# A graph propagation kernel: the ring for the adjacency loads cut into eight 512 KB slots, with mirrored blocks loaded by column halves

## What was changed

- The ring has eight slots of 512 KB instead of four of 1 MB. Its size in bytes is the same.
- A mirrored block is loaded by column halves: 512 rows by 256 columns, so a row of it is 1 KB instead of 2 KB. Each half feeds one pair of transposes and is released by that pair. The order for an off-diagonal unit becomes mirrored half 0, natural half 0, mirrored half 1, natural half 1; it was both mirrored halves, then both natural ones.
- The load of x is issued ahead of unit (0, 2) in the middle of the step, no longer ahead of the last block.
- The store of a batch moves from ScalarE to SyncE's queue and one step on: in step b, batch b-3 is stored ahead of the second mirrored half of unit (0, 1), the ninth load of the step.
- The set of units whose `s_store` has two places is the same three, written as a set.

```diff
-W_SLOTS = 4
+W_SLOTS = 8
@@
     for u, (I, J) in enumerate(UNITS):
-        if I != J:
-            out.append((J, I, u, True))
-        out.append((I, J, u, False))
+        for h in range(2):
+            if I != J:
+                out.append((u, I, J, h, True))
+            out.append((u, I, J, h, False))
@@
-X_LOAD_AT = LOAD_OF[0, 0]
+X_LOAD_AT, STORE_LOAD_AT = LOAD_OF[(*UNITS[5], 0, True)], LOAD_OF[(*UNITS[3], 1, True)]
@@
-        w_ring = sbuf("w_ring", [P, W_SLOTS, KB, SB])
+        w_ring = sbuf("w_ring", [P, W_SLOTS, 2 * SB])
@@
+            def store(q):
+                sp.wait_ge(normed, q + 1)
+                sp.dma_start(node_rows(out[bass.ds(q, 1), :, :]), res[:, :, :]).then_inc(out_stored, 16)
...
+                    if m == STORE_LOAD_AT and has(b, 3):
+                        store(b - 3)
+                    if m == X_LOAD_AT and has(b, 1):
+                        if has(b, 2):
+                            sp.wait_ge(x_added, b - 1)
+                        load_x(b, parity)
+                    if has(batch_before, 0):
+                        if mirror_before:
+                            sp.wait_ge(mirrored, batch_before * NP + 2 * unit_before + half_before + 1)
+                        else:
+                            sp.wait_ge(summed, batch_before * NC + KB * unit_before + 2 * half_before + 2)
+                    slot = w_ring[:, m % W_SLOTS, :]
+                    if is_mirror:
+                        sp.dma_start(slot.rearrange("p (r c) -> p r c", r=KB),
+                                     node_rows(adj[bass.ds(b, 1), J * SB:(J + 1) * SB, I * SB + 2 * P * h:I * SB + 2 * P * (h + 1)]))\
+                            .then_inc(w_landed[m % W_SLOTS], 16)
+                    else:
+                        first = I * SB + 2 * P * h
+                        sp.dma_start(slot.rearrange("p (r c) -> p r c", r=2),
+                                     node_rows(adj[bass.ds(b, 1), first:first + 2 * P, J * SB:(J + 1) * SB]))\
+                            .then_inc(w_landed[m % W_SLOTS], 16)
...
             all_steps(step)
+            store(B - 3)
@@
-                            if n == STORE_AT and has(b, 2):
-                                store(q)
@@
                 for c in (2 * m, 2 * m + 1):
                     _, I, J, k, col0, _ = CHUNKS[c]
-                    load = LOAD_OF[J, I]
+                    if I != J and k % 2 == 0:
+                        pe.wait_ge(*landed(b, LOAD_OF[I, J, k // 2, True]))
                     for j in range(col0 // P, KB):
-                        if k == 0 and j % 2 == 0:
-                            pe.wait_ge(w_landed[load % W_SLOTS][j // 2], 16 * (b * (NL // W_SLOTS) + load // W_SLOTS + 1))
...
+                        if I == J and k == 0 and j % 2 == 0:
+                            pe.wait_ge(*landed(b, LOAD_OF[I, J, j // 2, False]))
```

More of the change, by code:

```diff
@@ L49 @@
 UNITS = [(2, 2), (1, 1), (3, 3), (0, 1), (2, 3), (0, 2), (1, 3), (0, 3), (1, 2), (0, 0)]
-DOUBLED = 3
+DOUBLED = {(1, 1), (2, 2), (3, 3)}
 def both(*units):
@@ L90, in places @@
         for parity in range(2):
-            if parity == 1 and u >= DOUBLED:
+            if parity == 1 and (I, J) not in DOUBLED:
                 s_at[1, I, J, k] = s_at[0, I, J, k]
@@ L113 @@
 NL = len(LOADS)
-LOAD_OF = {(row, col): m for m, (row, col, _, _) in enumerate(LOADS)}
+LOAD_OF = {load[1:]: m for m, load in enumerate(LOADS)}
 assert NL % W_SLOTS == 0
@@ L259 @@
 RESIDUAL_AT, CENTRE_AT, NORMALISE_AT = 5, 9, 16
-SQUARE_AT, ROOT_AT, STORE_AT = 8, 11, 15
+SQUARE_AT, ROOT_AT = 8, 11
 END_TILED = [g for g, (_, tiles) in enumerate(END_GROUPS) if tiles]
@@ L362, in propagate @@
         square_of = y_t[:, :, :].rearrange("p s (t c) -> p (s t) c", c=C)
-        end_res, end_square = (w_ring[:, i, 0:2, :].rearrange("p k (t c) -> p (k t) c", c=C) for i in range(2))
+        end_res, end_square = (w_ring[:, i, :].rearrange("p (t c) -> p t c", c=C) for i in range(2))
         y = psum("y", [P, 2, SB])
@@ L369, in propagate @@
         turned = psum("turned", [P, BACK_BANKS, SB])
-        w_landed = [[sem(f"w_landed{i}_{h}") for h in range(2)] for i in range(W_SLOTS)]
+        w_landed = [sem(f"w_landed{i}") for i in range(W_SLOTS)]
         x_landed = [sem(f"x_landed{i}") for i in range(2)]
@@ L483, in end_piece, with landed, w_blocks, w_mirror @@
             return row_halves(end_tile(n)[:, 0:width]), half_blocks(end_banks(g)[:, :, at:at + width // 2])
-        def w_blocks(m, row_block, first, end):
-            return w_ring[:, m % W_SLOTS, row_block, P * first:P * end]
+        def landed(b, m):
+            return w_landed[m % W_SLOTS], 16 * (b * (NL // W_SLOTS) + m // W_SLOTS + 1)
+        def w_blocks(I, J, k, first):
+            at = SB * (k % 2)
+            return w_ring[:, LOAD_OF[I, J, k // 2, False] % W_SLOTS, at + P * first:at + SB]
+        def w_mirror(I, J, j, k):
+            if I == J:
+                return w_ring[:, LOAD_OF[I, J, j // 2, False] % W_SLOTS, SB * (j % 2) + P * k:SB * (j % 2) + P * k + P]
+            at = SB // 2 * j + P * (k % 2)
+            return w_ring[:, LOAD_OF[I, J, k // 2, True] % W_SLOTS, at:at + P]
         def half_of_u(i):
@@ L544, in step @@
                     return
-                for m, (row, col, u, _) in enumerate(LOADS):
-                    before = (m - W_SLOTS) % NL
+                for m, (u, I, J, h, is_mirror) in enumerate(LOADS):
+                    unit_before, _, _, half_before, mirror_before = LOADS[(m - W_SLOTS) % NL]
                     batch_before = b if m >= W_SLOTS else b - 1
[L548 to L568, removed]
@@ L669, in add_mirror @@
                 _, I, J, k, col0, _ = CHUNKS[c]
-                m = LOAD_OF[I, J]
                 if c % 2 == 0:
                     dve.wait_ge(mirrored, b * NP + c // 2 + 1)
-                    dve.wait_ge(w_landed[m % W_SLOTS][k // 2], 16 * (b * (NL // W_SLOTS) + m // W_SLOTS + 1))
+                    dve.wait_ge(*landed(b, LOAD_OF[I, J, k // 2, False]))
                 chunk = mirrored_chunk(parity, c)
-                dve.tensor_tensor(chunk, chunk, row_halves(w_blocks(m, k, col0 // P, KB)), ALU.add).then_inc(summed, 1)
+                dve.tensor_tensor(chunk, chunk, row_halves(w_blocks(I, J, k, col0 // P)), ALU.add).then_inc(summed, 1)
             def times_a(b, parity, c):
@@ L683, in times_a @@
                 if k == 0:
-                    read = b - (1 if u >= DOUBLED else 2)
+                    read = b - (2 if (I, J) in DOUBLED else 1)
                     if due(count := read * NB + UNIT_DONE[I, J]):
@@ L1038, in turn_pair @@
                 what, n, step_before = ring_before("pair", m)
-                register = not isinstance(b, int)
-                waited = False
                 if what == "y":
@@ L1043, in turn_pair @@
                         pe.wait_ge(y_scaled, b - 1)
-                        waited = True
                 elif due(count := (b - step_before) * NC + 2 * n + 2):
                     pe.wait_ge(s_ready, count)
-                    waited = True
                 banks = pair_banks(ring_pair(parity, "pair", m))
@@ L1050, in turn_pair @@
                     _, I, J, k, col0, _ = CHUNKS[c]
-                    load = LOAD_OF[J, I]
+                    if I != J and k % 2 == 0:
+                        pe.wait_ge(*landed(b, LOAD_OF[I, J, k // 2, True]))
                     for j in range(col0 // P, KB):
-                        if k == 0 and j % 2 == 0:
-                            pe.wait_ge(w_landed[load % W_SLOTS][j // 2], 16 * (b * (NL // W_SLOTS) + load // W_SLOTS + 1))
[L1055 to L1058, removed]
+                        if I == J and k == 0 and j % 2 == 0:
+                            pe.wait_ge(*landed(b, LOAD_OF[I, J, j // 2, False]))
                         at = chunk_at(c) + H * j - col0 // 2
                         for h in range(2):
-                            last = pe.transpose(banks[:, h, at:at + H], w_ring[row_half(h), load % W_SLOTS, j, P * k:P * k + P],
+                            last = pe.transpose(banks[:, h, at:at + H], w_mirror(I, J, j, k)[row_half(h), :],
                                                 ident[row_half(h), row_half(h)])
```

## The computation

```python
Ws = 0.5 * (W + jnp.swapaxes(W, -1, -2))        # W = adj, 8 x 2048 x 2048
A = jax.nn.sigmoid(U @ U.T)                     # U 2048 x 16
K = Ws * A[None, :, :]
deg = jnp.maximum(K.sum(axis=-1), EPS)
d = jax.lax.rsqrt(deg)
K = K * d[:, :, None] * d[:, None, :]
y = w_scale * jnp.einsum('bnm,bmc->bnc', K, x)
x = _layernorm(x + y, axis=-1)
```

## The kernel as it stood

| What | Value |
| --- | --- |
| median of 3 runs | 528.16 us (526.02 to 535.95) |
| profiled execution | 532.02 us, span 530.2 us |
| busy TensorE / VectorE / ScalarE / GpSimd | 456.5 / 409.9 / 345.5 / 338.3 us |
| SyncE's queue | 88736 packets, 138.69 MB, 76.8% of 16 DMA engines' span |
| ScalarE's queue (mostly the stores of `res`, 256 B packets) | 16176 packets, 4.06 MB, 3.4% of 16 DMA engines' span |
| issue to landing, median | blocks 7.4 us, x 6.7 us, store of `res` 15.1 us |
| x loads issued in two successive steps | at 285.36 and 343.06 us, so a step is 57.7 us |

### Its profile

One profiled execution on the slowest core, in us unless ns is written; L12 is line 12 of the kernel. 1 busy time (PEld: TensorE's weight loads), 2 busy tenths in 40 slices (PEclk: granted clock), 3 DMA queues, 4 the chain that ended last, 5 costly groups with the idle time before them and its releaser, 6 DMA issues.

```text
span 530.2 us, 14922 instructions
## 1 busy us (share of the span) xinstructions
PE 456.5 (86%) x5680; PEld 242.9 (46%) x5680; DVE 409.9 (77%) x772; ACT 345.5 (65%) x965; POOL 338.3 (64%) x323
## 2 busy tenths in 40 slices
PE   4777689999998799979998899979998899989992
PEld 3434345455454454445454454445444454445540
DVE  4697769778998399878997699869997599854533
ACT  3587748766777558757776757865876567866321
POOL 1288727874788457993878657884699457972110
PEclk9999999999999799999999999999999899989997
DMA  8899978989699968999699968998799968950020
GB/s 266 267 333 380 279 264 292 364 275 351 222 327 329 328 203 267 354 299 373 209 319 322 366 239 273 381 320 299 260 325 330 336 200 284 384 136 1 2 60 21
DMA packets 104983, 143.71 MB, mean 271 GB/s; under 512 B 39376, under 2 KB 39376, under 8 KB 104912
## 3 DMA queue, kind: packets, MB, share of 16 engines
q1 hardware_dynamic: 88736, 138.69, 76.8%
q10 hardware_dynamic: 16176, 4.06, 3.4%
HBM read 138.54 MB, written 4.19 MB: 269 GB/s over the span
## 4 chain that ended last, share of the span: by engine, by line
PE 55%; DMA 24%; ACT 6%; DVE 6%; issue 5%; SPq 4%; DVEq 0%; ACTq 0%
PE y L1142 25%; DMA w_ring<-in_adj_dram 24%; PE mirror L1061 10%; PE y L1156 8%; PE turned L1115 6%; SPq L566 4%; DVE mirror L675 2%; ACT summed_row L876 2%; ACT back L902 1%; PE turned L1074 1%; PE y L1029 1%; ACT y_t L908 1%; DVE x_scaled L719 1%; PE mirror L1134 1%; ACT a_store L883 1%
## 5 line engine op out<-in xcount | busy, mean ns | idle before, releaser
L644 POOL TENSOR_TENSOR colacc<-colacc,s_store 128x512 f32<-128x512 f32 (+2 forms) x232 | 265.3, 1144 | 58.5 <-DVE s_store L691 30.2
L675 DVE TENSOR_TENSOR mirror<-mirror,w_ring 128x512 f32<-128x512 f32 (+1 forms) x320 | 180.9, 611 | 61.0 <-PE mirror L1061 39.7
L1142 PE MATMUL y<-s_store,x_scaled 128*64 128x512 f32 (+3 forms) x640 | 203.9, 559 | 4.1 <-DVE x_scaled L719 4.0
L691 DVE TENSOR_TENSOR s_store<-mirror,a_store 128x512 f32<-128x512 f32 (+1 forms) x320 | 179.2, 602 | 21.6 <-PE y L1142 20.2
L902 ACT ACTIVATE back<-turned 128x512 f32<-128x512 f32 x210 | 116.9, 595 | 111.0 <-PE turned L1115 72.0
L876 ACT ACTIVATE summed_row<-s_store 128x512 uint8<-128x512 f32 (+1 forms) x320 | 176.9, 564 | 0.0
L1156 PE MATMUL y<-back,x_scaled 128*64 128x512 f32 (+3 forms) x504 | 162.3, 535 | 0.0
L1061 PEld LDWEIGHTS mirror<-ident,w_ring 64*128 64x128 f32 x2176 | 89.9, 150 | 144.9 <-issue 62.9
L1061 PE MATMUL mirror<-ident,w_ring 64*128 64x64 f32 x2176 | 114.4, 243 | 38.7 <-DMA w_ring<-in_adj_dram 34.2
L1115 PE MATMUL turned<-ident,s_store 64*128 64x64 f32 x1680 | 74.5, 228 | 12.4 <-ACT back L902 12.4
L1142 PEld LDWEIGHTS y<-s_store,x_scaled 128*64 128x64 f32 x640 | 54.8, 140 | 62.8 <-issue 49.0
(11 more groups left out here) (73 smaller groups left out, 212.3 us busy)
## 6 DMA issues: line engine op xcount, KB each, us to landing
w_ring<-in_adj_dram SPq DMA_DIRECT2D x256, 512.0 KB, 7.4
x_in<-in_x_dram SPq DMA_DIRECT2D x8, 512.0 KB, 6.7
out_dram<-res ACTq DMA_DIRECT2D x7, 512.0 KB, 15.1
out_dram<-w_ring ACTq DMA_DIRECT2D x3, 128.0 KB, 2.6
res<-in_L_gnn_U_dram SPq DMA_DIRECT2D x1, 128.0 KB, 4.1
out_dram<-w_ring SPq DMA_DIRECT2D x1, 128.0 KB, 2.3
w_col<-in_L_gnn_w_scale_dram ACTq DMA_DIRECT2D x1, 0.5 KB, 3.3
```

What stands on the lines that cost most here:

```text
L644: pool.tensor_tensor(acc, acc, chunk, ALU.add).then_inc(cols_added, 1)
L675: dve.tensor_tensor(chunk, chunk, row_halves(w_blocks(m, k, col0 // P, KB)), ALU.add).then_inc(summed, 1)
L691: dve.tensor_tensor(row_halves(s_store[:, at:at + width]), mirrored_chunk(parity, c), row_halves(a_store[:, a0:a0 + width]), ALU.mult).the ...
L1142: pe.matmul(y[lane(J), J % 2, P * block0:SB], x_scaled[:, KB * I + k, :], s_store[:, at:at + SB - P * block0], start=first[J] == ("natural ...
```

## Expected

No single engine fills a step; waits for blocks late in it were the time to win. 1.4 + 2.3 - 1.3 - 0.7 = 1.7 us a step, times 7.5 steps about 12.7 us, gave 515.5 us, range 503 to 530.

## Measured

The kernel now needs 3.3% less time.

The changed kernel took 510.43 us (median of 4 runs, 509.52 to 512.46) against 529.46 us of the kernel before: a ratio of 0.9667 with a 95% interval of 0.9602 to 0.9732. It is faster by 3.3%. The ratios leave out executions that lie over 1.5% above the fastest of their kernel, while the medians take in all of them, so the two can differ by some microseconds.

The account below looks back on a forecast made before the run.

Parts of the forecast that it names:

- waits for blocks late in the step: TensorE at mirrored transposes, late in a step: 3.5 us a step of waits, with 2.6 us of VectorE's beside it.
- The shorter rows of the mirrored blocks: Loads of mirrored blocks: 3072 rows of 2 KB a batch become 6144 of 1 KB, costing 1.3 us a step.
- The finer ring: Mirrored blocks: 512 KB comes free a pair earlier and one fewer is needed at first, winning 1.4 us a step.
- The load of x: Leaves the busy part of the step: its 2048 packets of 256 B cost 2.3 us of all engines, won each step.
- The store: Issued about the last sum of a step, 9.4 us before y's scaling; lateness lengthens the step, estimated 0.7 us lost.
- the slower side: Store lands 15.1 us after issue, VectorE stalls 5.7 us in each of 5 steps, ending at 539 us; slower: chance 0.11.

## Looking back

### Why the forecast held, and where a step of it was off

**The main cause.** The kernel is faster because the store of the result and the load of x, 512 KB each in 256 B rows, leave the late stretch of a step, where the DMA queues run at up to 400 GB/s and TensorE waits for adjacency blocks. With both moved and the old ring kept, the kernel took 508.9 us, 4.0% less than before (ratio 0.9599, 0.9542 to 0.9655). With the new ring and neither move it took 527.9 us, ratio 0.9991. TensorE's waits for blocks fell from 14.5 to 5.9 us in 240 us of the changed kernel, and a step at full clock from 58.3 to about 56.1 us.

**That the end was bounded by waits for blocks late in the step** held. So did the way and about the size: 12.7 us were forecast, from 528.2 to 515.5 us, and the ratio gives 17.6 us (the medians 529.5 and 510.4 us give 19 us). The sum hides terms that missed in both directions, as told below, so that it came this near is in part luck.

**The shorter rows of the mirrored blocks** were to cost 1.3 us a batch, worked out from packets of 256 B and 2 KB. Put alone into the kernel before they cost 1.8% or 9.6 us, 1.2 us a batch, with an interval from 0.4 to 2.0 us. That step held.

**The finer ring** was to give 1.4 us a step. Together with its short rows it gave nothing (ratio 0.9991, 0.9941 to 1.004), which is the sum that was forecast. But on top of the two moves it adds nothing either, with its rows in it: 508.9 us without ring, 510.4 us with it, and the two intervals overlap. When the earlier release of the mirrored half was undone in the changed kernel it took 511.2 us. Where TensorE hardly waits for blocks any more, neither the longer reach nor its price is seen. The ring shows a worth where one of the transfers is still late: with the store early and x late the kernel took 528.4 us without the ring (ratio 0.9995) and 511.6 us with it (0.9756).

**The load of x** was to give 2.3 us a step, as a term that adds to the others. With the new ring and a late store it gives somewhat less: 527.9 us with x late and 516.9 us with x early, 11 us by the medians and 13.5 us by the ratios, so 1.6 to 1.9 us a step. Beside an early store it gives nothing that can be seen with the new ring (511.6 against 510.4 us), and all with the old one (528.4 against 508.9 us). Ring, short rows and x were to win 18 us together; with the store alone left late on ScalarE's queue the kernel took 516.9 us, 2.65% or 14 us less than before.

**The store** is the step that failed. It was priced only as a danger, 0.7 us a step lost because the scaling of y might wait for it, a size that no row gave. It cost nothing: the store was issued 1.1 us behind the last sum of a step, landed 6.9 us later where the slower side supposed 15.1 us, and was there 1.5 us ahead of the scaling, so VectorE never stood for it. What the sum left out is that the store leaves the crowded stretch, where it had taken 15.1 us to land. With x and ring changed that is worth 6.5 us by the medians (516.9 to 510.4 us) and 4 us by the ratios, whose intervals overlap. With the ring alone changed it is worth 16 us by the medians (527.9 to 511.6 us) and 12 us by the ratios. With the sign of this term wrong the forecast came out too cautious.

**The danger named for the slower side** is near. With the store issued by ScalarE 2.9 us later in the step, the kernel took 513.3 to 522.3 us in four executions, and in the longest of them the scaling of y ran 1.6 to 3.7 us late in three steps.

**Why the terms do not add.** Two things that the sum did not hold are in the traces. First, a step has a floor: one with both moves and the old ring, in which TensorE waited for no block, still took 55.5 us, so once the waits are gone further relief is worth nothing. Second, TensorE's clock. With the ring alone the waits got fewer (14.5 to 10.6 us in 240 us), but those at the last block of a step stayed, and there the granted clock fell to about 0.7 over two stretches of 3 us; VectorE then waited 3.03 us for products for which it waited 1.61 us in the changed kernel. Six of seven steps with the ring alone ran at a mean clock of 0.94 to 0.97, where six of the changed kernel's seven are at 1.00, and TensorE was busy about 1.5 us a step longer. Against the kernel before, four steps with the ring alone show TensorE busy for 214.9 instead of 210.5 us. That is 4.4 us more, where the waits for blocks were 3.9 us less: what the ring saved in waits went into this. With the store alone moved the picture is similar in one trace (waits down to 9.5 us, clock under full in five of seven steps) but weaker over its ten executions.

This second part is argued and not shown. The clock was read from the rows and not changed by itself in a run. How much of the missing gain it explains is an estimate: 1.5 us a step over six steps is 9 us of the 12 to 16 us between the ring alone and the ring with the early store. Why the clock fell there also stays open, as the kernel before waited longer for the same block (1.31 and 0.86 us against 0.75 and 0.96 us) in a step that kept its full clock. How much x alone gives in the old ring was not run.

### What to carry to other kernels

Small transfers that no engine waits for still cost when they are issued into the stretch where the big ones decide; look for the stretch in which the queues have slack, and move them there, but check how long after its issue a store is needed again. Don't judge such measures one at a time: here the ring alone and the early store alone gave nothing, and any two of the three measures (ring, early store, early x) together gave 2.4% to 4.0%. When waits fall and the time does not, look at the granted clock of whole steps and at what remains as the longest single wait.

### What was unexpected of the hardware

- Short waits of TensorE can go with a fall of its clock, but their length did not tell when. With the ring alone it waited 0.75 and 0.96 us for the halves of the last block, was busy 2.25 and 2.04 of 3 us, and the granted clock was 1.00, then 0.74 and 0.69. In the kernel before, at the same place of a step, it waited 1.31 and 0.86 us, was busy 1.84 and 1.99 of 3 us, and the clock stayed at 1.00.
- The queue of a late store matters. On SyncE's queue, in front of the loads, it landed in 10.2 us and the kernel took 531.9 us; on ScalarE's own queue it landed in 14.3 us and the kernel took 516.9 us. The slower landing was the cheaper one. That the loads are then not behind the store is the likely reason, but no run separates it from others.
